# A graph kernel whose first layer, like the second, is summed over sorted cells by one-hot products

## What was changed

Round 0 no longer reads a table. `phase_prepare` leaves the rows h themselves on chip (in `k.x`) and the self terms. `phase_sort`, the former `phase_first`, has no gathers, sums 136 columns (attributes and counts) instead of 264, and takes the greatest absolute value of the rows for their scale. The former `phase_second` is now `phase_cells(nc, k, l)` and runs twice; for l = 0 it also transposes each new h, makes the self term of round 1 with it, and finds the scale of round 1 at its end. The table is made only in `phase_table`, which does its work in the wide path alone; the inputs here take the narrow one.

```diff
+AW = D + RELATIONS
...
                 phase_prepare(nc, k)
                 renew(nc, k)
-                phase_first(nc, k)
+                phase_sort(nc, k)
                 renew(nc, k)
-                phase_second(nc, k)
+                phase_cells(nc, k, 0)
                 renew(nc, k)
+                phase_cells(nc, k, 1)
+                renew(nc, k)
+            phase_table(nc, k)
+            renew(nc, k)
...
 def phase_prepare(nc, k):
...
-                    e.activation(tsb[:, slot, :], pt[:, bass.ds(t & 1, 1), :].rearrange("p a c -> p (a c)"), ACT.Copy)
...
-                    e.dma_start(k.table_d[0][bass.ds(t * (P * RELATIONS), P * RELATIONS), :]
-                                .rearrange("(p r) f -> p (r f)", r=RELATIONS), tsb[:, slot, :]).then_inc(t_out[slot], 16)
...
+                e.wait_ge(rows_ps, tb + 1)
+                e.activation(k.x[:, bass.ts(tb, SEG), :].rearrange("p t f -> p (t f)"), prow[:, 0:SW], ACT.Copy)
+                e.activation(k.self_[:, bass.ts(tb, SEG), :].rearrange("p t f -> p (t f)"), pself[:, 0:SW], ACT.Copy)
+                e.drain().then_inc(rows_kept, 1)
...
+                    e.transpose(prow[:, i * P:(i + 1) * P], ht[:, i * P:(i + 1) * P], k.ident[:, :])
+                    m = e.matmul(pself[:, i * P:(i + 1) * P], ht[:, i * P:(i + 1) * P], k.loop[:, 0, :], start=True, stop=True)
...
-def phase_first(nc, k):
+def phase_sort(nc, k):
...
-        @block.gpsimd
-        def _(e):
-            with e.Fori(0, NT) as t:
-                for g in range(GROUPS):
-                    e.wait_ge(rec_in[g], (t + 1) * 16)
-                    e.wait_ge(ring, t * GROUPS + (g + 1))
-                    e.sem_inc(turn, 1)
-                    for j in range(g * PER, (g + 1) * PER):
-                        e.indirect_dma_start(
-                            out=rows[:, j, 0:D], out_offset=None, in_=k.table_d[0],
-                            in_offset=bass.IndirectOffsetOnAxis(ap=recs[:, j, 4:5].bitcast(I32), axis=0),
-                        ).then_inc(gathered[g], 16)
...
-                    e.wait_ge(gathered[g], (t + 1) * (16 * PER))
...
-                        m = e.matmul(acc[:, 0:GW], hot[:, j, :], rows[:, j, :], start=j == 0, stop=j == SLOTS - 1)
+                        m = e.matmul(acc[:, 0:AW], hot[:, j, :], rows[:, j, :], start=j == 0, stop=j == SLOTS - 1)
...
-                        if g == 1:
-                            turn_h(t - 1, second)
-                        if g == 2:
-                            self_terms(t - 1, second)
...
-                e.wait_ge(h_made, t + 1)
-                e.activation(k.spare[:, bass.ds(t, 1), :].rearrange("p a f -> p (a f)"), h[:, :], ACT.Copy).then_inc(h_kept, 1)
-                e.wait_ge(ht_ps, t + 1)
-                e.activation(ht[:, :], pm[:, 0:P], ACT.Copy).then_inc(ht_sb, 1)
...
-                e.scalar_tensor_tensor(h[:, :], agg[:, 0:D], norm, k.self_[:, bass.ds(t, 1), :].rearrange("p a f -> p (a f)"),
-                                       ALU.mult, ALU.add)
...
-def phase_second(nc, k):
+def phase_cells(nc, k, l):
...
+        first_layer = l == 0
+        state = k.x if first_layer else k.spare
...
+                def turn_h(t):
+
+                    e.wait_ge(h_made, t + 1)
+                    e.wait_ge(ht_sb, t)
+                    e.transpose(agg[:, P:2 * P], hrow[:, :], k.ident[:, :]).then_inc(ht_ps, 1)
+
+                def self_term(t):
+
+                    e.wait_ge(ht_sb, t + 1)
+                    e.wait_ge(self_kept, t)
+                    e.matmul(agg[:, 2 * P:3 * P], ht[:, :], k.loop[:, 1, :], start=True, stop=True).then_inc(self_ps, 1)
...
+                        if first_layer and not first and b == TURN_AT:
+                            turn_h(t - 1)
+                        if first_layer and not first and b == SELF_AT:
+                            self_term(t - 1)
...
+                def move_h(t):
+
+                    e.wait_ge(h_made, t + 1)
+                    e.activation(k.spare[:, bass.ds(t, 1), :].rearrange("p a f -> p (a f)"), hrow[:, :], ACT.Copy).then_inc(h_kept, 1)
+                    e.wait_ge(ht_ps, t + 1)
+                    e.activation(ht[:, :], agg[:, P:2 * P], ACT.Copy).then_inc(ht_sb, 1)
+
+                def keep_self(t):
+
+                    e.wait_ge(self_ps, t + 1)
+                    e.activation(k.self_[:, bass.ds(t, 1), :].rearrange("p a f -> p (a f)"), agg[:, 2 * P:3 * P], ACT.Copy)\
+                     .then_inc(self_kept, 1)
...
+def phase_table(nc, k):
...
+            only(e, k, True, run)
```

More of the change, by code:

```diff
@@ L275, in phase_prepare @@
         tiles_made, tiles_out, rows_in = sem("tiles_made"), sem("tiles_out"), sem("rows_in")
-        wr_made, var_made = sem("wr_made"), sem("var_made")
-        ht_ps, ht_sb, t_ps, t_bank = sem("ht_ps"), sem("ht_sb"), sem("t_ps"), sem("t_bank")
-        t_out = [sem(f"t_out{i}") for i in range(TSLOTS)]
+        var_made = sem("var_made")
+        ht_ps, ht_sb, rows_ps, rows_kept = sem("ht_ps"), sem("ht_sb"), sem("rows_ps"), sem("rows_kept")
         block = ctx.enter_context(nc.Block())
@@ L395, in _ @@
             e.wait_ge(weights_in, 9 * 16)
-            e.sem_inc(t_bank, 2)
+            e.wait_ge(consts, 9)
             with e.Fori(0, NSEG) as tb:
@@ L403, in _ @@
                 m.then_inc(ht_ps, 1)
+                e.wait_ge(rows_kept, tb)
                 e.wait_ge(ht_sb, tb + 1)
-                e.wait_ge(wr_made, 1)
                 for i in range(SEG):
[L407 to L414, removed]
+                    e.transpose(prow[:, i * P:(i + 1) * P], ht[:, i * P:(i + 1) * P], k.ident[:, :])
+                    m = e.matmul(pself[:, i * P:(i + 1) * P], ht[:, i * P:(i + 1) * P], k.loop[:, 0, :], start=True, stop=True)
+                m.then_inc(rows_ps, 1)
         @block.vector
@@ L536, in phase_first @@
         recs = sb("recs", [P, SLOTS, REC])
-        rows = sb("rows", [P, SLOTS, GW])
+        rows = sb("rows", [P, SLOTS, AW])
         hot = sb("hot", [P, SLOTS, P])
-        agg = sb("agg", [P, GW])
+        agg = sb("agg", [P, AW])
         small = sb("small", [P, 4, RELATIONS])
         best = sb("best", [P, 1])
-        h = sb("h", [P, D])
-        ht = sb("ht", [P, P])
         wrec = sb("wrec", [P, QUADS, REC])
@@ L572, in phase_first @@
         shotx = sb("shotx", [P, 2, P], F16)
-        last = sb("last", [P, 2])
-        lastr = sb("last_row", [1, 2, P])
+        last = sb("last", [P, 3])
+        lastr = sb("last_row", [1, 3, P])
         lastv = sb("last_values", [1, 4])
@@ L630, in _ @@
                      .then_inc(rec_in[g], 16)
-                    e.dma_start(rows[:, s, D:2 * D],
+                    e.dma_start(rows[:, s, 0:D],
                                 k.ins["edge_attr_128"][bass.ds(c * CHUNK, P * SLOTS), :]
                                 .rearrange("(p j) f -> p j f", p=P)[:, s, :]).then_inc(attr_in[g], 16)
-        @block.gpsimd
-        def _(e):
-            with e.Fori(0, NT) as t:
-                for g in range(GROUPS):
-                    e.wait_ge(rec_in[g], (t + 1) * 16)
-                    e.wait_ge(ring, t * GROUPS + (g + 1))
-                    e.sem_inc(turn, 1)
-                    for j in range(g * PER, (g + 1) * PER):
-                        e.indirect_dma_start(
-                            out=rows[:, j, 0:D], out_offset=None, in_=k.table_d[0],
-                            in_offset=bass.IndirectOffsetOnAxis(ap=recs[:, j, 4:5].bitcast(I32), axis=0),
-                        ).then_inc(gathered[g], 16)
         @block.tensor
@@ L711, in turn_counts @@
                 e.wait_ge(cnt_moved, t * (len(BLOCKS) * QUARTERS) + blocks_of(g) * QUARTERS)
-                if g == 0:
-                    e.wait_ge(t_sb, t + 1)
-                if g < len(FLIP_AT) or final:
+                if g == 4 and not final:
+                    e.wait_ge(key_out, t * 2 + 4)
+                else:
                     e.wait_ge(by_dst_moved, t * NSEG + g)
[L716 to L721, removed]
                 for i in range(SEG):
@@ L731, in turn_keys @@
                 m.then_inc(key_ps, 1)
-            def turn_h(t, first):
-                e.wait_ge(h_made, t + 1)
[L736 to L746, removed]
             def tile(t, first, second):
                 for g in range(GROUPS):
-                    e.wait_ge(gathered[g], (t + 1) * (16 * PER))
                     e.wait_ge(hot_made, t * GROUPS + (g + 1))
@@ L797, in _ @@
             e.wait_ge(key_out, NT * 2)
-            for i in range(2):
+            for i in range(3):
                 m = e.transpose(sort[0:1, i * P:(i + 1) * P], last[:, i:i + 1], k.ident[:, :])
@@ L802, in _ @@
             e.wait_ge(by_dst_moved, NT * NSEG)
-            e.matmul(pm[:, 0:1], one_row[:, :], lastv[:, 1:2], start=True, stop=True).then_inc(scale_ps, 1)
+            e.matmul(pm[:, 0:1], k.one_row[:, :], lastv[:, 1:2], start=True, stop=True).then_inc(scale_ps, 1)
         @block.scalar
         def _(e):
```

(206 more changed lines are left out.)

42 lines of the change are left out of this document (6 added, 36 removed).

## What the kernel has to compute

```
h = node_feat @ W_emb + b_emb
norm = _edge_norm(etype, dst, h.dtype)        # one number per destination node
for l in range(L):
    W = jnp.einsum('rb,bdf->rdf', w_coe[l], bases[l])     # 8 relations
    T = jnp.einsum('nd,rdf->rnf', h, W)
    msg = T[etype, src] * norm
    agg = jax.ops.segment_sum(msg, dst, num_segments=N)
    h = agg + h @ self_loop[l]
    h = bn_gamma[l] * (h - bn_mean[l]) * jax.lax.rsqrt(bn_var[l] + BN_EPS) + bn_beta[l]
    h = jax.nn.relu(h)
```

## Baseline

| | before |
|---|---|
| device time, median of three | 5462.99 us |
| the profiled execution: its span | 6552.0 us |
| PE busy (matmul) | 4572.2 us, 70% |
| DVE busy | 3824.8 us, 58% |
| ACT busy | 2467.8 us, 38% |
| POOL busy | 2455.4 us, 37% |
| moved by the DMA queues | 935.71 MB, mean 143 GB/s |

### Its profile

One profiled execution on the slowest core, in us unless ns is written; L12 is line 12 of the kernel. 1 busy time (PEld: TensorE's weight loads), 2 busy tenths in 40 slices (PEclk: granted clock), 3 DMA queues, 4 the chain that ended last, 5 costly groups with the idle time before them and its releaser, 6 DMA issues. The chain is left out here.

```text
span 6552.0 us, 158080 instructions
## 1 busy us (share of the span) xinstructions
PE 4572.2 (70%) x54120; PEld 3412.4 (52%) x54121; DVE 3824.8 (58%) x8449; ACT 2467.8 (38%) x3932; POOL 2455.4 (37%) x2046
## 2 busy tenths in 40 slices
PE   5465666566665565666656499999989566666879
PEld 2244444444444444444444366666655366666768
DVE  4155555545554555555545566666650689999942
ACT  2123333223322323333323366666620355555700
POOL 0444454444544454444544000000000067777700
PEclk8777777777777777777777699999999777888889
DMA  5444444444444444444444422222259333444378
GB/s 196 141 127 142 142 146 144 132 131 132 147 135 135 142 141 141 140 138 147 143 136 140 143 77 79 77 79 76 79 186 300 105 148 148 157 157 157 108 238 282
DMA packets 678650, 935.71 MB, mean 143 GB/s; under 512 B 150867, under 2 KB 573374, under 8 KB 672542
## 3 DMA queue, kind: packets, MB, share of 16 engines
q1 hardware_dynamic: 469222, 545.66, 26.3%
q10 hardware_dynamic: 152888, 273.31, 11.4%
q0 software_dynamic: 56448, 115.72, 7.1%
HBM read 653.23 MB, written 281.17 MB: 143 GB/s over the span
## 5 line engine op out<-in xcount | busy, mean ns | idle before, releaser
L643 POOL DMA_INDIRECT f_rows<-table,f_recs x1715 | 1659.7, 968 | 1868.5 <-DMA f_recs<-edge_records 1209.6
L756 PE MATMUL f_acc<-f_rows,f_hot 128*128 128x264 f32 x3430 | 1126.6, 490 | 111.4 <-issue 62.8
L756 PEld LDWEIGHTS f_acc<-f_rows,f_hot 128*128 128x128 f32 x3430 | 815.4, 247 | 295.4 <-issue 95.0
L2083 PE MATMUL a_psum<-state_and_spare,a_weights 128*128 (+1 forms) x4802 | 662.0, 308 | 290.0 <-POOL a_weights L2033 165.6
L2033 POOL TENSOR_TENSOR a_weights<-a_powers,a_counts 128x896 f32<-128x896 f16 x245 | 730.4, 2988 | 284.6 <-ACT a_powers L2123 263.6
L2083 PEld LDWEIGHTS a_psum<-state_and_spare,a_weights 128*128 128x128 f32 x4802 | 651.8, 224 | 303.7 <-issue 204.7
L1240 ACT ACTIVATE g_grow<-g_gps 128x512 f16<-128x512 f32 x1225 | 667.1, 595 | 343.0 <-PE g_gps L1177 342.5
L816 ACT ACTIVATE f_counts_by_destination<-f_pm 128x896 f16<-128x896 f16 x343 | 314.6, 917 | 1225.7 <-PE f_pm L723 822.6
L1197 PE MATMUL g_zps<-g_ohot,g_grow 32*128 32x256 f16 x19992 | 655.1, 269 | 0.4 <-issue 0.4
L1279 DVE TENSOR_SCALAR g_ohot<-count,slot_target 128x256 f16<-128x256 f16 x2499 | 537.4, 282 | 151.3 <-PE g_zps L1197 151.1
L1021 DVE TENSOR_TENSOR state_and_spare<-f_count_up,f_key 128x2048 f16<-128x2048 f16 x196 | 349.8, 1785 | 455.9 <-PE f_cnt L705 377.1
(11 more groups left out here) (280 smaller groups left out, 6329.3 us busy)
## 6 DMA issues: line engine op xcount, KB each, us to landing
f_rows<-in_edge_attr SPq DMA_DIRECT2D x343, 320.0 KB
g_srow<-slot_sources SPq DMA_DIRECT2D x245, 320.0 KB
counts_by_destination_f<-f_counts_by_destination ACTq DMA_DIRECT2D x343, 224.0 KB
no_edge_penalty<-f_pen ACTq DMA_DIRECT2D x343, 224.0 KB
s_ring<-counts_by_destination_f SPq DMA_DIRECT2D x98, 784.0 KB
a_pen<-no_edge_penalty SPq DMA_DIRECT2D x49, 1568.0 KB, 9.9
a_counts<-counts_by_source_f SPq DMA_DIRECT2D x49, 1568.0 KB, 6.8
e_ring<-counts_by_source_f SPq DMA_DIRECT2D x343, 224.0 KB, 3.7
```

The lines of the kernel that those rows point to most:

```text
L643: e.indirect_dma_start(out=rows[:, j, 0:D], out_offset=None, in_=k.table_d[0], in_offset=bass.IndirectOffsetOnAxis(ap=recs[:, j, 4:5].bitc ...
L756: m = e.matmul(acc[:, 0:GW], hot[:, j, :], rows[:, j, :], start=j == 0, stop=j == SLOTS - 1)
L2083: m = e.matmul(psum[:, 4 + i // 3, i % 3 * (D + 4):i % 3 * (D + 4) + D + 1], weights[:, j, i * P:(i + 1) * P], k.msg[:, bass.ds(hb * SEG + ...
```

## Forecast, written ahead of the run

It took the sorting loop as bound by a chain across TensorE, ScalarE and VectorE, the added pass by a full TensorE. Sum: 5463 + 1180 - 490 - 65 = 6088 us; predicted 6090 us, between 5850 and 6290 us.

## Timing with the edit

Change in run time: +16.5%.

The kernel took 6366.82 us (median of four runs, 6354.14 to 6371.72) against 5464.85 us before: a ratio of 1.1646 with a 95% interval of [1.1629, 1.1662], 902 us more.

What follows compares the result with a forecast made beforehand.

Steps and rivals of the forecast that it cites:

- the second at 555 us: All that the change takes away: 490 us saved in the sorting stage and 65 us in the preparation.
- The pass would be added in full, at about 1180 us, since TensorE is full there: Second cell pass: 49 tiles of 23.2 us, 1135 us, plus two products per tile and stage ends, about 1180 us.
- The preparation would save 65 us: Preparation: without its table, stored before the first gathers near 235 us, it ends some 65 us sooner.
- The gathers do not bound the sorting stage: Sorting stage: GpSimd waits 380 of 1000 us for records; matmuls using the gathered rows idle only 18 us.
- The sorting tile would fall from 52.5 to 42.5 us in a timed run and save 490 us: Sorting stage, `phase_first` before the change: a timed tile takes 52.5 us before and 42.5 us after, 490 us saved.
- The starting level: Sorting tile before, taken as 52.5 us: 48 if other stages run as profiled, 59 if all shrink alike.
- The narrower sum would free some 10 us of TensorE a tile: Sorting stage: a sum pass took 0.33 us, one of 128 columns elsewhere 0.13; some 10 of 43 us a tile go.
- VectorE is a floor at 36 us: Sorting stage: VectorE is busy 37.5 us per tile, loses only about 1 us; the tile cannot fall below some 36.
- The loop is a chain across TensorE, ScalarE and VectorE: Sorting stage: no engine is full; the loop is a chain across these three engines with stores behind it.

## Looking back

### Why the prediction was right in direction and wrong in size

The main cause of the loss is the second pass over the cells: with it left out the new kernel took 5233.5 us, with it 6366.8 us, so it costs some 1139 us; all that the change takes away was worth 237 us. The prediction had the first nearly right and put the second at 555 us. The runs, each one step further, part the 902 us:

| step | time | worth |
|---|---|---|
| before | 5465.0 | |
| the gathers out | 5417.2 | -48 |
| the sum and its copy over 136 columns instead of 264 | 5383.9 | -33 |
| the rest of the change, the pass left out (fill of 5.3 us taken off) | 5228.2 | -156 |
| the added pass | 6366.8 | +1139 |

Of the 156 us the traces put some 70 in the preparation, which started the sorting stage at 212 us in the kernel of 5383.9 us and at 141 us in the new one. The other 86 us are what is left for the new h, its transpose and its self term, taken out of the sorting loop, less two reductions of 13.3 us together that are new at its start; this part was not run alone. The steps of 48 and 33 us are differences of medians; runs of one kernel lay 14 to 21 us apart.

- *The pass would be added in full, at about 1180 us, since TensorE is full there.* Right but for 41 us: it cost 1139 us, with TensorE busy 97% at a clock of 1.00. The tile was over-sized, at 23.2 us: the window from which it was counted ran some 50 us past the last gather, while successive gathers of the new pass are 22.35 us apart.
- *The preparation would save 65 us.* Right: 71 to 77 us by the traces.
- *The gathers do not bound the sorting stage.* Right: without them the kernel before took 5417.2 us, 48 us less.
- *The sorting tile would fall from 52.5 to 42.5 us in a timed run and save 490 us.* This is the step that failed, and it put the measured time above the range. The stage shrank by 175 us, from 50.0 to 46.4 us a tile with its ends: 315 us of the forecast saving were not there. The fall of 10 us a tile is as large as the time that the narrower sum was to free on TensorE, as if the tile shrank by all of it. On the kernel without its gathers the narrower sum gave 33 us, 0.7 us a tile. The starting level was 2.5 us high as well: it stood between two ways to scale an overlong profiled execution, and the lower one, 48 us, that only this stage was stretched, was the nearer.
- *The narrower sum would free some 10 us of TensorE a tile.* Over-sized: the two figures it was taken from, 0.33 and 0.13 us a pass over 70 passes, would even give 14 us, but the second belongs to another stage with a clock of 0.99. With the gathers out and the sum narrowed, a pass of it fell from 0.30 to 0.20 us, 6.6 us a tile; the other products took 2.1 us a tile more, as the granted clock fell from 0.91 to 0.78 (a mean between the two levels, 1.2 and 2.4 GHz) when TensorE did less. The Trainium skill, in "TensorE: Matmul & The Clock Gate", section "Part 1: The HAM clock gate", says that the clock is set by how busy TensorE has been recently; this pair of traces agrees with it. In all TensorE's busy time fell by 4.5 us a tile, from 35.5 to 31.0, and all but 0.7 us of that went to waits.
- *VectorE is a floor at 36 us.* The number holds (799 us busy of 1000 at 44.5 us a tile are 35.6 us), but it was treated as a distant floor. VectorE's busy time per tile was 37.5 us in the stretched profile and 36.9 us, the doubled instruction taken off, in a trace that agrees with its timed runs. In a timed tile of 50 us it was thus busy three quarters of the stage already, and the change takes only about 1 us a tile off it. An instruction of 2.2 us made twice cost 1.7 us a tile before and 1.9 us after, so most of what is added on VectorE shows in the time. The Trainium skill, in "Perfetto Trace Analysis", section "Identifying the Most-Contended Engine", tells the reader to find the bottleneck among VectorE, ScalarE and GpSimd by occupancy. The traces of the sorting stage agree: VectorE at 78% to 80% is the one whose work shows in the time, and the 68% of GpSimd hardly did.
- *The loop is a chain across TensorE, ScalarE and VectorE.* Not refuted. VectorE was still idle 20% of the new stage, and TensorE waited 160 us of 1000 for ScalarE there. From the kernel before without its gathers to the new kernel VectorE's work fell from 36.7 to 35.6 us a tile, but the steady tile from 47.0 to 44.5, by more than that. No run shortened VectorE's work or changed ScalarE's, so how the pace divides between them is open.

### What to carry to other kernels

Before scaling a profile that is longer than the timed runs, work out busy time per tile for each engine and divide by the tile of the timed run: an engine that is busy most of the tile there, here VectorE with 37 of 50 us, leaves little for a removal elsewhere to give. Work that runs beside such an engine can be worth far less than its duration: 35 gathers of 0.97 us each, 34 us of a tile of 50 us, gave back one microsecond. Time freed on one engine is not time saved: 4.5 us a tile of TensorE gave 0.7 us. Replacing such hidden work by a stage between barriers, on an engine that is full there, added that stage whole: 1139 us by leaving it out, 1145 us by its stretch of the trace.

### What the runs showed of the hardware

- An idle GpSimd did not make VectorE faster: the 2.2 us instruction that was doubled took 2.20 us with gathers in flight and 2.20 us without.
- Less work on TensorE lowered its granted clock: from 0.91 to 0.78 by the narrower sum and its copy alone, at 67% busy instead of 76%. The busy share of a stage does not order the clocks by itself: the new kernel was busy 65% there at 0.81. The same 128x128 transposes of the count matrices rose from a mean of 230 ns to 265 ns with the narrower sum.
